# Where an 8-expert layer forms the high and low parts of its weights: in one block, or behind the first routing and between groups

### What does this kernel compute?

```python
# 4096 tokens of width 128; ff0 uses the same weights both times
x = x + 0.5 * ff0(layernorm(x))     # 8 experts, top 1
x = x + attention(layernorm(x))     # 16 heads, causal, 16 sequences of 256
x = x + 0.5 * ff0(layernorm(x))
x = x + 0.5 * ff1(layernorm(x))     # 32 routed experts, top 6
x = x + linear_attention(layernorm(x))
x = x + 0.5 * ff1(layernorm(x))

def ff0(x):
    expert_id = argmax(x @ wr + br)
    h = gelu(x @ w1[expert_id] + b1[expert_id])     # 128 -> 512
    return h @ w2[expert_id] + b2[expert_id]        # 512 -> 128
```

### Which lines change?

The forming is cut into eight phases. w1 follows the first half's routing; b2, b1 and w2 follow the second's; the others are placed behind groups 1, 4, 7 and 10 of the first 8-expert layer and behind group 2 of the second. The loads of wqk, wd, wg and wu are issued from ScalarE between groups. b1 has a staging buffer of its own. The loads' order on SyncE is changed: `ones16`, which the ranking needs, is loaded ahead of w1.

```diff
-        big = [R[:, R.shape[1] - U0 * P:], sb("stage_b", [P, U1 * P])[:, :]]
-        FILLS = [[("w1",), ("w2",), ("b1",)], [("wr", "b2", "wv", "bv2", "cw"), ("bqk2", "wqk"), ("wd",), ("wg",), ("wu",)]]
+        big = [R[:, R.shape[1] - U0 * P:], sb("stage_b", [P, U1 * P])[:, :], sb("stage_c", [P, E0 * P])[:, :]]
+        FILLS = [[("w1",), ("w2",)], [("wr", "b2", "wv", "bv2", "cw"), ("bqk2", "wqk"), ("wd",), ("wg",), ("wu",)], [("b1",)]]
...
-        SPLIT_PHASES = [["wr"], ["w1", "b2", "wv", "bv2", "cw", "w2", "bqk2", "wqk", "b1"], ["wd", "wg", "wu"]]
-        split_stage = {1: 0, 2: 1}
+        SPLIT_PHASES = [["wr"], ["w1"], ["b2", "b1", "w2"], ["wv", "bv2", "cw"], ["bqk2", "wqk"], ["wd"], ["wg"], ["wu"]]
+        SPLIT_AT = {(0, 1): 3, (0, 4): 4, (0, 7): 5, (0, 10): 6, (1, 2): 7}
+        FETCH_AT = {(0, 2): ("bqk2", "wqk"), (0, 5): ("wd",), (0, 8): ("wg",), (1, 0): ("wu",)}
...
-        LOADS = ["w1", "rank", "tile_no", "before", "block_ones", "neg_qlo", "neg_klo", "wo0", "bo0", "pick",
-                 "mask_rhs", "mask_lhs", "ones16", "eb", "wq1", "wk1", "wv1", "wo1", "bq1", "bk1", "bv1", "bo1", "decay",
-                 "w2", "bqk2", "wqk", "b1",
-                 "wd", "wg", "wu"]
-        LATE_LOADS = ["wg", "wu"]
+        LOADS = ["rank", "tile_no", "before", "ones16", "block_ones", "w1", "b1", "neg_qlo", "neg_klo", "wo0", "bo0", "pick",
+                 "mask_rhs", "mask_lhs", "eb", "wq1", "wk1", "wv1", "wo1", "bq1", "bk1", "bv1", "bo1", "decay", "w2"]
...
-                if n == "before":
+                if n == "w1":
                     sp_zero(sp, 0)
-                if n == "block_ones":
+                if n == "b1":
                     sp_zero(sp, 1)
...
+        def act_fetch(act, names):
+
+            split_ready(act, *fill_of[names[0]])
+            for n in names:
+                act.dma_start(dest(n), t[n]).then_inc(load_sem(n), 16)
...
@@ in f0_act, behind outputs(g)
+                if (n, g) in SPLIT_AT:
+                    act_split(act, SPLIT_AT[n, g])
+                if (n, g) in FETCH_AT:
+                    act_fetch(act, FETCH_AT[n, g])
...
@@ in f0_dve, behind the parts of group g + 1
+                if (n, g) in SPLIT_AT:
+                    dve_split(v, SPLIT_AT[n, g])
...
@@ SyncE
-                    if n == 1:
-                        sp_weights(sp, LATE_LOADS)
...
@@ ScalarE
-                    first_act(act, n, 0)
-                    first_act(act, n, 1)
-                    for phase, at in split_stage.items():
-                        if at == n:
-                            act_split(act, phase)
+                    for half in range(2):
+                        first_act(act, n, half)
+                        if n == 0:
+                            act_split(act, 1 + half)
...
@@ VectorE, in the loop over halves
                     f0_route_dve(v, n, half)
-                for phase, at in split_stage.items():
-                    if at == n:
-                        dve_split(v, phase)
+                    if n == 0:
+                        dve_split(v, 1 + half)
```

More of the change, by code:

```diff
@@ L225, in macaron @@
         LOAD_GROUPS = {"first": ["wr", "b2", "wv", "bv2", "cw", "rows_lo", "br"],
-                       "ff0": ["rank", "tile_no", "before", "block_ones"],
-                       "at": ["neg_qlo", "neg_klo", "wo0", "bo0", "pick", "mask_rhs", "mask_lhs", "ones16"],
+                       "ff0": ["rank", "tile_no", "before", "ones16", "block_ones"],
+                       "at": ["neg_qlo", "neg_klo", "wo0", "bo0", "pick", "mask_rhs", "mask_lhs"],
                        "ff1": ["eb"],
@@ L261, in sp_loads @@
                         sp.dma_start(dest(n), t[n]).then_inc(load_sem(n), 16)
-            sp_weights(sp, [n for n in LOADS if n not in LATE_LOADS])
+            sp_weights(sp, LOADS)
         def sp_weights(sp, names):
```

### What does the profiler show before the change?

How to read it: one execution, slowest core, us unless ns; L and a number is a source line. 1 busy time by engine, 2 the same in 40 slices (tenths; PEclk the granted TensorE clock), 3 DMA queues, 4 the chain that set the end, 5 groups by cost and what they waited for, 6 DMA issues and landing times.

```text
span 1419.4 us, 28036 instructions
## 1 busy us (share of the span) xinstructions
PE 1155.6 (81%) x9480; PEld 680.3 (48%) x9480; DVE 1015.5 (72%) x2461; ACT 735.4 (52%) x1221; POOL 680.7 (48%) x821
## 2 busy tenths in 40 slices
PE   1119995898999997417996889999999999999998
PEld 1117773466565664305775335454554444545443
DVE  5735554788888886554455778878878888888875
ACT  1223332354555554213333667777776676766664
POOL 4750141472333333472060786656655555565664
PEclk9999996898999997557999899999999999999999
DMA  7160110000000000024121533433333333433343
GB/s 240 37 217 24 33 53 15 15 18 1 2 1 0 0 0 2 6 72 139 31 54 31 127 118 107 115 102 102 116 111 109 106 105 107 115 112 114 128 133 100
DMA packets 90739, 107.15 MB, mean 75 GB/s; under 512 B 13806, under 2 KB 54512, under 8 KB 89980
## 3 DMA queue, kind: packets, MB, share of 16 engines
q1 hardware_dynamic: 86524, 97.19, 22.6%
q0 software_dynamic: 4096, 8.40, 2.1%
HBM read 88.76 MB, written 16.78 MB: 74 GB/s over the span
## 4 chain that ended last, share of the span: by engine, by line
PE 42%; DVE 19%; issue 19%; POOL 9%; ACT 7%; DMA 2%; SPq 2%; POOLq 0%; DVEq 0%; ACTq 0%
PE PS L1064 4%; POOL R L1642 4%; PE PS L1066 4%; PE PS L1065 4%; PE PS L587 3%; PE PS L575 3%; DVE PS L1191 3%; DVE R L1203 2%; PE PS L571 2%; PE PS L1087 2%; PE PS L1089 2%; PE PS L1088 2%; POOL R L1144 2%; PE PS L577 2%; PE PS L589 2%
## 5 line engine op out<-in xcount | busy, mean ns | idle before, releaser
L1144 POOL TENSOR_TENSOR R<-R 128x512 f16<-128x512 f32 x256 | 297.6, 1163 | 227.0 <-ACT R L1129 226.3
L1191 DVE SCALAR_TENSOR_TENSOR PS<-PS,R 128x512 f32<-128x512 f32 x256 | 177.1, 692 | 103.3 <-ACT R L1123 53.2
L1129 ACT ACTIVATE R<-R 128x512 f16<-128x512 f32 x256 | 160.6, 627 | 144.8 <-DVE R L1203 144.4
L1203 DVE TENSOR_TENSOR R<-PS,R 128x512 f32<-128x512 f32 x256 | 174.7, 683 | 5.6 <-POOL R L1144 2.1
L1123 ACT ACTIVATE R<-PS 128x512 f32<-128x512 f32 x256 | 150.7, 589 | 42.0 <-PE PS L1066 40.4
L488 POOL DMA_INDIRECT R<-sorted_y,pos x64 | 62.1, 970 | 159.1 <-DMA sorted_y<-R 144.9
L1457 ACT ACTIVATE R<-PS 128x768 f32<-128x768 f32 x128 | 103.6, 809 | 57.0 <-PE PS L1340 55.4
L642 ACT ACTIVATE R<-PS 128x512 f32<-128x512 f32 x96 | 57.3, 597 | 139.2 <-PE PS L577 127.7
L1087 PE MATMUL PS<-R,wd_hi 128*128 128x512 f16 x256 | 98.0, 383 | 29.9 <-POOL R L1144 28.8
L1639 POOL TENSOR_TENSOR carrier<-minus_half 128x1 f32<-128x1 f32 x128 | 25.2, 197 | 196.7 <-ACT R L1457 196.3
L679 DVE CAST R<-R 128x512 f16<-128x512 f32 x96 | 43.8, 456 | 105.1 <-PE PS L589 97.9
(11 more groups left out here) (287 smaller groups left out, 3186.5 us busy)
## 6 DMA issues: line engine op xcount, KB each, us to landing
R<-routed SPq DMA_DIRECT2D x512, 128.0 KB, 3.0
R<-sorted_x SPq DMA_DIRECT2D x12, 512.0 KB, 6.6
sorted_y<-R SPq DMA_DIRECT2D x24, 256.0 KB, 2.3
R<-in_w SPq DMA_DIRECT2D x2, 2048.0 KB, 9.3
sorted_x<-zeros SPq DMA_DIRECT2D x12, 256.0 KB, 4.6
X<-in_x SPq DMA_DIRECT2D x4, 512.0 KB, 4.9
out<-X SPq DMA_DIRECT2D x8, 256.0 KB, 3.2
sorted_x<-R,pos POOLq DMA_INDIRECT x64, 2.2
```

The source lines that it names most:

```text
L1129: act.activation(h_hi[:, (u - 1) % H_BUF, :], t2[:, (u - 1) % 2, :], ACT.Copy).then_inc(S("f1_hi"), 1)
L1144: g.tensor_tensor(h_lo[:, u % H_BUF, :], t2[:, u % 2, :], h_hi[:, u % H_BUF, :], ALU.subtract).then_inc(S("f1_lo"), 1)
L1191: v.scalar_tensor_tensor(PS[:, 2 + b, :], PS[:, 2 + b, :], INV_A, gate[:, u % G_BUF, :], ALU.mult, ALU.mult)\
L1203: v.tensor_tensor(t2[:, b, :], PS[:, 2 + b, :], w_rows[:, u % W_BUF, :], ALU.mult).then_inc(S("f1_t2"), 1)
```

### How fast was the old version?

| | us |
|---|---|
| median of 3 runs | 1422.25 (1419.78 to 1423.93) |
| profiled execution | 1421.14 |
| its span | 1419.4 |
| TensorE busy | 1155.6 (81%) |
| VectorE busy | 1015.5 (72%) |
| ScalarE busy | 735.4 (52%) |
| GpSimd busy | 680.7 (48%) |
| load of w1 or w2 (2048 KB), issue to landing | 9.3 |
| read of sorted rows (512 KB), issue to landing | 6.6 |

### Did it help?

The edit saved 3.0% of the run time.

The kernel after takes 1379.74 us (median of 4 runs, 1378.5 to 1380.56) against 1422.51 us before: a ratio of 0.970, with a 95% interval of 0.9684 to 0.9715. The profiled execution took 1380.56 us, with a span of 1378.8 us.

The account below looks back on a forecast made before the run. The prediction held that TensorE waits for both 8-expert layers' group starts, held by the forming of weights. Gains of 23 and 19 us, 42 - 1 = 41 us off 1422, gave 1381 us, range 1373 to 1393.

Parts of the forecast that it names:

- First layer, 23 us forecast: First 8-expert layer's start: weights ready at 73.6 us plus 1.8 for transpose and copies, first XL copy 75.4 instead of 98.3.
- The price of the forming left behind the routing: First layer, behind the second routing: 4.4 us for w2 and twice 0.60 + 1.27 for b2 and b1, together 8.1 us.
- w1's forming behind the first routing: First layer: w1 formed behind the first half's routing, its 4.36 us roughly paid by the ranking's earlier constant.
- Second layer, 19 us forecast: Second 8-expert layer's start: first XL copy estimated at 626.9 instead of 646.3 us, a gain of 19 us.
- nothing stands behind the routing: Second layer: after routing ends at 625.22 us, only transposes and copies precede the first XL copy, estimated at 626.9.
- late rows: Milder miss: sorted-row reads, behind GpSimd's scatters and in a busy DMA queue, land after 73.6 us, losing 5 to 8 us.
- 1 us charged: Between groups: forming wqk, wd, wg, wu and small ones on engines with room costs 1 us in all.
- the 19.4 that the estimate gives: Second layer's start: the estimate's first XL copy at 626.9 us against 646.3 before, stated as a gain of 19 us.

### Why was the prediction right, and which steps of it missed?

The kernel took 1379.7 us for a forecast of 1381. **The main cause is that the expert groups of both 8-expert layers start earlier, because the forming of high and low parts of weights (and the loads that it waits for) no longer stands between the second routing and the groups, but for 8.2 us of it in the first layer.** Between the traces before and after, the first XL copy of a group (the low half of the first rows, which every group needs) moved from 98.3 to 75.6 us in the first layer, and from 66.6 to 49.1 us behind the first normalisation in the second: 22.7 + 17.5 = 40.2 of the 40.6 us by which the span fell.

- **First layer, 23 us forecast, 22.7 measured.** The price of the forming left behind the routing (b2, b1 and w2) was right: 8.1 us forecast, and 65.70 to 73.88 = 8.2 us in the chain. With w1 put back behind the second routing the kernel took 1389.1 us, its first XL copy came 8.4 us later, and its chain held w1's 4.36, the 8.54 us wait for w2 and w2's high part again.
- **What the first layer's gain consists of was missed.** The prediction put the whole of it on the forming. But in the kernel before the forming ended at 91.4 us, 7 us ahead of the first XL copy at 98.3, where transposes and copies need under 2; SyncE had its first read of the sorted rows behind a load of wd, which waited for a staging buffer until 89.4, and the rows landed at 96.5. With only that order changed (reads ahead of the weights' loads, no forming moved) the kernel took 1416.4 instead of 1421.6 us, and the first XL copy came at 93.1. So about 5.2 of the 22.7 us come with the order of the queue alone. The sum was right because it went from one XL copy to the other and not from the end of the forming.
- **w1's forming behind the first routing is paid by the earlier constant (`ones16`, which the ranking waits for), as forecast.** What stands behind the second routing began at 65.70 us after and at 65.45 before, although w1's 4.33 us had been put ahead of that routing. With the constant loaded late the kernel took 1386.8 us, with the forming of w1 and the first XL copy 5.2 us later each.
- **Second layer, 19 us forecast, 17.5 measured.** The step that failed is "nothing stands behind the routing". Something does: the last scatter of the first half, and the read behind it. The routing ended at 600.3 us, but the sorted rows landed at 602.1 and TensorE began at 602.2. So the first XL copy came 3.6 us behind the routing, where the prediction allowed 1.7; these 1.9 us are the miss. The prediction had late rows among its risks, but in the first layer, where the chain shows no wait for them. With wu formed behind this routing again the kernel took 1380.3 us and started its groups as early (49.2 us behind the normalisation), so it isn't VectorE that holds the start now. With only wd, wg and wu moved between groups the start came at 49.1 us too, and the kernel took 1395.8 us. Before the change the forming held it: with all forming left in place and the reads merely put ahead of the loads, the first XL copy came 67.1 us behind the normalisation, against 66.6.
- **What was moved between groups costs nothing, for 1 us charged.** In the first layer, with wqk, wd, wg and the small ones formed between groups, the groups took 123.5 us against 123.7. In the stretch from 140 to 180 us TensorE was busy 36.9 us with the low part of wd formed beside it and 37.0 in the kernel before, at a granted clock of 1.00 both times.
- **Two terms were not in the sum.** The attention, where nothing was changed, took 2.1 us less in the trace after. In the seven traces of this case it lay between 355.7 and 359.2 us, for kernels with the change and without, so this is its spread. A part of it is seen at its last chunk, where the chain has sixteen matmuls in 3.64 us before (granted clock 0.50 from 570 to 574 us, the lower level of 1.2 GHz) and in 1.99 us after (1.00 from 547 to 549.2 us, the upper level of 2.4 GHz). And the second layer's groups took 1.4 us more in the trace after, which goes with one long VectorE instruction that the last section shows.
- **That the total came so near is in part luck.** The second start brought 1.9 us less than the 19.4 that the estimate gives, while the 1 us charged for the work between groups wasn't paid, and the attention's 2.1 us less and the groups' 1.4 us more were in no term.

### What carries over to other kernels?

Work that a later stage alone needs goes where the engines have slack and the limiting engine has none, and if its data come through a shared staging buffer, the load moves with it. Before crediting a gain to the arithmetic that is moved, look at what is queued behind the loads that feed it: a load that waits for its buffer holds back every unrelated transfer of the same issuing engine (5.2 us of the kernel's time at one place here, won by order alone). When a wait is taken out, compute when the next input arrives; in the second layer it was 2 us away.

### What did the runs show of the hardware that was not expected?

A VectorE subtract with two inputs in SBUF, 0.69 us as a rule, once took 6.34 us, from just before a row of eight GpSimd additions to 0.55 us behind it. The timeline of the kernel after, 696 to 705 us:

```profile
696.58 6.34 DVE L689 TENSOR_TENSOR R<-R 128x512 f16<-128x512 f32 x1
...
696.88 5.49 POOL L500 TENSOR_TENSOR X<-X,R 128x256 f32<-128x256 f32 x8
```

The Trainium skill, "SBUF — State Buffer", in its section on the two separate sides, says that VectorE, in an instruction with two inputs in SBUF, and a GpSimd instruction that reads SBUF contend for a shared port pair, which is locked for a whole instruction and not divided. The trace agrees that one engine holds up the other, and here the subtract lasted through eight GpSimd instructions. In each of the seven traces the additions stand once in each 8-expert layer. In twelve of these fourteen places they took 0.90 to 0.99 us each (median) instead of 0.72, and the longest subtract 1.1 us, as if the two engines took turns; why they don't at the other two isn't shown. It doesn't take the change: the kernel before with its reads put first shows one of 6.36 us too, in its first layer, where the adds took 0.72 us each. The two stretches of groups that hold such a subtract are 125.2 and 125.0 us long, and the other twelve, of the same seven traces, 123.5 to 124.0, so it goes with about 1.3 us of time.

The other way round, GpSimd's scatters are longer beside the forming. The timeline of the kernel before, 625 to 652 us:

```profile
643.08 0.96 POOL L480 DMA_INDIRECT sorted_x<-R,pos  x1 [0.30 <-issue]
...
644.04 2.29 DVE L297 SCALAR_TENSOR_TENSOR wu_lo<-stage_b,wu_hi 128x2048 f16<-128x2048 f32 x1 [7.16 <-ACT wu_hi L291]
...
644.34 2.83 POOL L480 DMA_INDIRECT sorted_x<-R,pos  x1 [0.31 <-issue]
```

A scatter that takes 0.96 us alone takes 2.83 beside a low part of 2.29 us and ends 0.8 us after it. In this stretch no scatter lies on the chain that ended last.
